# Two-layer decoder: the second feed-forward quantization's scaling moved from POOL and DVE to DVE alone, with its scales read from PSUM

**Profiler page.** How to read it: one execution, slowest core, us unless ns; L and a number is a source line. 1 busy time by engine, 2 the same in 40 slices (tenths; PEclk the granted TensorE clock), 3 DMA queues, 4 the chain that set the end, 5 groups by cost and what they waited for, 6 DMA issues and landing times.

```text
span 480.5 us, 6017 instructions
## 1 busy us (share of the span) xinstructions
PE 395.3 (82%) x2048; PEld 309.4 (64%) x2048; DVE 323.6 (67%) x582; ACT 280.0 (58%) x603; POOL 185.0 (38%) x211
## 2 busy tenths in 40 slices
PE   2839898687688878999997899596798688999995
PEld 1617777565476555887775777475586466877884
DVE  3398925998859976573349544898869896646620
ACT  2322353666478456566664369854497647684476
POOL 4241521706544472541224232606446454810032
PEclk9969989898789898999999999978889999999998
DMA  5992010001000000000010000000000000000002
GB/s 147 250 299 87 0 45 1 1 1 44 0 1 0 1 1 0 1 1 1 0 46 0 1 1 18 26 2 1 0 1 0 0 2 1 1 0 1 1 0 89
DMA packets 17373, 12.91 MB, mean 27 GB/s; under 512 B 6759, under 2 KB 16320, under 8 KB 17344
## 3 DMA queue, kind: packets, MB, share of 16 engines
q1 hardware_dynamic: 16880, 12.32, 8.3%
q10 hardware_dynamic: 144, 0.20, 0.7%
q0 software_dynamic: 320, 0.02, 0.1%
HBM read 10.23 MB, written 2.10 MB: 26 GB/s over the span
## 4 chain that ended last, share of the span: by engine, by line
PE 38%; DVE 35%; ACT 12%; issue 6%; POOL 4%; DMA 3%; SPq 1%; POOLq 0%; ACTq 0%; DVEq 0%
PE bank L608 7%; PE bank L643 7%; DVE arena L1445 4%; DVE arena L1362 4%; PE bank L770 4%; PE bank L752 4%; DVE arena L1442 3%; PE bank L590 3%; PE bank L700 3%; DVE colmax L1408 3%; ACT xn L850 3%; PE bank L624 2%; DVE pad L1416 2%; PE bank L760 2%; DVE arena L1462 2%
## 5 line engine op out<-in xcount | busy, mean ns | idle before, releaser
L1037 POOL TENSOR_TENSOR rstd<-vareps,halfneg 128x2 f32<-128x2 f32 x48 | 35.2, 733 | 181.6 <-ACT xn L850 164.8
L1475 DVE TENSOR_REDUCE smax<-bank 128x8 f32<-128x512 f32 x32 | 22.0, 687 | 31.0 <-PE bank L752 30.9
L624 PE MATMUL bank<-W_out_sb,arena 128*128 128x256 f32 x128 | 31.7, 399 | 8.5 <-ACT arena L974 5.2
L990 ACT ACTIVATE arena<-arena 128x512 f32<-128x512 f32 x32 | 20.0, 625 | 25.6 <-DVE arena L1480 25.6
L624 PEld LDWEIGHTS bank<-W_out_sb,arena 128*128 128x128 f32 x128 | 24.4, 196 | 16.0 <-ACT arena L974 8.1
L752 PE MATMUL bank<-kbd,arena 128*128 128x512 f32 x64 | 34.5, 624 | 0.0
L1416 DVE SCALAR_TENSOR_TENSOR pad<-bank,fcs,pad 128x511 f32<-128x511 f32 x32 | 23.8, 745 | 14.6 <-ACT pad L942 14.6
L1462 DVE SCALAR_TENSOR_TENSOR arena<-pad,acs,arena 128x512 f32<-128x512 f32 x32 | 28.9, 906 | 6.4 <-POOL arena L1120 6.0
L770 PEld LDWEIGHTS bank<-vbd,arena 128*128 128x128 f32 x256 | 31.4, 192 | 2.4 <-DVE arena L1489 1.5
L770 PE MATMUL bank<-vbd,arena 128*128 128x34 f32 x256 | 31.4, 269 | 0.8 <-DVE arena L1489 0.7
L942 ACT ACTIVATE pad<-bank,fc,fcs 128x512 f32<-128x512 f32 x32 | 24.9, 778 | 9.1 <-PE bank L700 6.7
(11 more groups left out here) (208 smaller groups left out, 1113.1 us busy)
## 6 DMA issues: line engine op xcount, KB each, us to landing
xin<-in_x_dram SPq DMA_DIRECT2D x4, 512.0 KB, 3.7
arena<-in_L_ffn_w_dram SPq DMA_DIRECT2D x2, 1024.0 KB, 8.9
out_dram<-arena SPq DMA_DIRECT2D x8, 256.0 KB, 2.2
pad<-in_L_attn_W_in_dram SPq DMA_DIRECT2D x2, 512.0 KB, 6.3
arena<-in_L_attn_w_in_dram SPq DMA_DIRECT2D x2, 256.0 KB, 4.3
arena<-in_L_xattn_W_dram SPq DMA_DIRECT2D x1, 512.0 KB, 3.9
W_out_sb<-in_L_attn_W_out_dram SPq DMA_DIRECT2D x1, 512.0 KB, 6.2
arena<-in_dft_dram SPq DMA_DIRECT2D x2, 256.0 KB, 5.7
```

Source lines behind the costliest of these rows:

```text
L624: last = pe.matmul(p[tt // 2][:, tt % 2 * D:(tt % 2 + 1) * D], lhs[:, k, tt * P:(tt + 1) * P], weights[:, k, :], start=row is None and k = ...
L1037: done(pool.tensor_tensor(rstd[s][:, 2 * h:2 * h + 2], vareps[s][:, 2 * h:2 * h + 2], halfneg[:, 0:2], ALU.pow), "rstd", s)
```

**Starting point.**

| what | value |
|---|---|
| time, median of 3 runs | 480.55 us (479.9 to 480.75) |
| the profiled execution's own time | 482.32 us |
| its span in the profile | 480.5 us |
| busy PE / DVE / ACT / POOL | 395.3 / 323.6 / 280.0 / 185.0 us |
| mean granted clock of TensorE, share of full speed | 0.94 |
| chain that ended last, by engine | PE 38%, DVE 35%, ACT 12%, issue 6%, POOL 4% |
| of it, DVE rounding (L1445) and DVE scaling (L1442) | 4% and 3% |

**Task.**

```python
def act_quant(x):                       # per token
    scale = 127.0 / jnp.clip(jnp.max(jnp.abs(x), axis=-1, keepdims=True), 1e-05)
    return jnp.clip(jnp.round(x * scale), -128, 127) / scale

h = bit_linear(x, w1)                   # 256 -> 1024, quantized input and ternary weights
h = depthwise_conv1d(h.transpose(0, 2, 1), conv_w, conv_b)   # 3 taps along the tokens
h = jax.nn.silu(h.transpose(0, 2, 1))
out = bit_linear(h, w2)                 # act_quant(h), then 1024 -> 256
```

**Patch.** DVE multiplies all eight tiles and takes the scales straight from the PSUM bank. POOL's four multiplications and ACT's copy are gone, and with them the signal "scaled". DVE's steps are laid out so that tile m is multiplied before tile m - 1 is rounded. The bank is given back by DVE's last multiplication instead of ACT's copy. All four engines get new merge strings (each cut to its first line here).

```diff
-POOL_SCALES = (1, 3, 5, 7)
...
-    "scaled": len(POOL_SCALES),
...
 MERGE = {
     "pe":
-        "111000101001010010001111111111110000101011001111001000111011001111000000010111100110010001100000"
+        "100000111010100101001111111111110100011111100001000101110110011011000000001111100111100000100000"
...
     "act":
-        "101100001010000011111000000000011001010111110001001000000100000000000111011111111010101000010111"
+        "000001101000100111111000000101001101110010011000010100000000000101100100011111101101010101101010"
...
     "dve":
-        "100011001100100001010100110101110011101111000000001100101001110101010010000001011000100110011101"
+        "000100000110001110100101111111100101001101100011110000101110001001010001101010010100110100010000"
...
     "pool":
-        "000000110100100000001011110111110001101111011000000000000000001111111111111111111111000000000000"
+        "010000011000010001011001111111101111100000000010000100000011111111111111111100000000000000001110"
...
@@ ACT
-                p = side.full("scale")
-                read_by(s, "scale", act.activation(colmax[s][:, 1, :], p[:], ACT.Copy))
-                yield
                 yield from normalise_shifted(3, xn[s])
...
@@ POOL
-                side.read("scale")
-                for m in POOL_SCALES:
-                    done(pool.tensor_tensor(hid[s][:, m, :], hid[s][:, m, :], colmax[s][:, 1, :], ALU.mult),
-                         "scaled", s)
                     yield
                 yield from power(3)
...
@@ DVE
-                side.read("scale")
-                for m in range(KM):
-                    if m in POOL_SCALES:
-                        side.wait("scaled", POOL_SCALES.index(m) + 1)
-                    else:
-                        n = st(vec.tensor_tensor(hid[s][:, m, :], hid[s][:, m, :], colmax[s][:, 1, :], ALU.mult))
-                        yield
-                        wt(n)
-                    done(vec.tensor_scalar(hq[s][:, m, :], hid[s][:, m, :], MAGIC, -MAGIC, ALU.add, ALU.add), "hq", s)
-                    yield
+                p = side.full("scale")
+                n = {}
+                for m in range(KM + 1):
+                    if m < KM - 1:
+                        n[m] = st(vec.tensor_tensor(hid[s][:, m, :], hid[s][:, m, :], p[:], ALU.mult))
+                        yield
+                    if m == KM - 1:
+                        read_by(s, "scale", vec.tensor_tensor(hid[s][:, m, :], hid[s][:, m, :], p[:], ALU.mult))
+                        yield
+                    if m >= 1:
+                        if m - 1 < KM - 1:
+                            wt(n[m - 1])
+                        else:
+                            side.read("scale")
+                        done(vec.tensor_scalar(hq[s][:, m - 1, :], hid[s][:, m - 1, :], MAGIC, -MAGIC,
+                                               ALU.add, ALU.add), "hq", s)
+                        yield
                 wt(scaled)
```

More of the change, by code:

```diff
@@ L104 @@
     "pe":
-        "111000101001010010001111111111110000101011001111001000111011001111000000010111100110010001100000"
-        "001100010110101110100001010011110111101100001100001011110000000111000011101101000011111011001100"
-        "011101000111101000111010011111011001111100111100000000111101011000010100100000110001001111101100"
-        "00100100111111101001111000101111010110011011110010111110011111011110111001001111",
+        "100000111010100101001111111111110100011111100001000101110110011011000000001111100111100000100000"
@@ L109 @@
+        "001100000011111111000001100011110001000111010010101000000011110010011100001111101011111010010111"
+        "101011111100001111000110110101010001111101011100000110001111110011000000000001010110000101111100"
+        "00100100111111001100001111000111110101101110111001001111101110110111111101001111",
     "act":
-        "101100001010000011111000000000011001010111110001001000000100000000000111011111111010101000010111"
-        "111010011011011111010101000110000100000001011001111110011101011111110010101110011100001000011100"
@@ L112 @@
-        "000110001000100101110110010000010010101011011010001111110000110111001000100010000001101111111110"
-        "100100010011111101011110111110010001010011100001000000100110011111100111111111110011010110101111"
-        "10011011110101111101001001101101101001111",
-    "dve":
-        "100011001100100001010100110101110011101111000000001100101001110101010010000001011000100110011101"
[L117 to L121, removed]
+        "000001101000100111111000000101001101110010011000010100000000000101100100011111101101010101101010"
@@ new lines @@
+        "111111100101111000100001111000000000001001001111110010011011110110011100100110011100011000100010"
+        "010011001101010101111110101000101011010101010111100101001101010010000000100000000111111111111101"
+        "011111001001001111101110011001100000110100000000000101100111110101011101111011010110111111010111"
+        "11010110111010001110011111110100000111111",
+    "dve":
+        "000100000110001110100101111111100101001101100011110000101110001001010001101010010100110100010000"
+        "000000000000001011011001001011101111111111101001100110010010100110011111111111110111001011101011"
+        "001000011010101101110110011000111110010101001110010011110010110000100101000000001100001011100110"
+        "101000001010100100101010110100000000000011011110001100001111011011111111011011010001000101010100"
+        "111111111111111010001111010100001011111110010011110100111111011101101111100000000000000000000000"
+        "0000000000000000000111111111111111111111111111111111111111111111",
@@ L122 @@
     "pool":
-        "000000110100100000001011110111110001101111011000000000000000001111111111111111111111000000000000"
-        "0000000000101111111101111111000011111100001000001000000000111111111111111111111100001111000111",
+        "010000011000010001011001111111101111100000000010000100000011111111111111111100000000000000001110"
+        "1000100101011111111111111100001000000000000001111111111111111111000011110000000000011111111111",
 }
```

**Outcome.** Run time went down by 0.95%.

| | before | after |
|---|---|---|
| time, median of 20 runs each | 481.6 us (479.83 to 488.12) | 477.49 us (476.11 to 481.73) |
| ratio to before | | 0.9905, 95% interval 0.9883 to 0.9927 |
| the profiled execution, its span | 482.32, 480.5 us | 476.46, 474.6 us |
| mean granted clock of TensorE | 0.94 | 0.956 |

What follows compares the result with a forecast made beforehand. DVE was taken to bound the kernel between token scales and w2 matmuls, held up beside POOL. Saving 2.7 us per batch row, 10.8 over four, some 6 tenths reaching the end (6.5 us), gives 474 us, range 467 to 481.

Steps and rivals of the forecast that it cites:

- DVE bounds the way from the token scales to the w2 product: Token scales to w2 matmuls: DVE is the bound, 10.6 us in the third feed-forward, much of it standing still beside POOL.
- the prediction's sum: New scaling stretch on DVE: 8 x 0.61 + 8 x 0.38 = 7.9 us, without a wait on POOL.
- 2.7 us less in each batch row: Scaling stretch before the w2 product: 7.9 us against 10.6, saved in each of four batch rows.
- What a PSUM operand costs: DVE's multiplications: reading a PSUM bank costs no more than SBUF, 0.69 us as for the attention's subtraction.
- The term that was mis-sized: Scaling stretch: dropping ACT's copy of the scales takes 0.61 us off the chain.
- the 10.8 us: Scaling stretches of all four batch rows: total saving at 2.7 us each, before overlap.
- 6 tenths of 10.8 us: Whole kernel: the estimated share of the scaling saving that reaches the end, 6.5 us.
- The reason given: Overlap of two batch rows: TensorE partly has the other row's work, so shorter scaling there moves a wait, not the end.
- what the rows can't size: Every engine's queue: the new orders can add or take a few microseconds more.
- 484 us as the price: In-order queues: a waiting step ahead of the other slot's work loses over 6 us; chance of slower 0.15.

**Why the prediction was right, and where its terms were off.**

**The main cause of the outcome is the new scaling, not the new orders.** With the new scaling in the old orders the kernel took 475.74 us, 0.9848 of the time before (0.9803 to 0.9892); the full change gives 0.9905 (0.9883 to 0.9927). With the old scaling in the new orders (its steps set in at places that were chosen for it) it took 1.0146 of it. The orders add nothing that these runs can show; the two intervals touch, so whether they cost a few tenths of a per cent stays open.

**What bounded the stretch.** The prediction said that DVE bounds the way from the token scales to the w2 product and is held up beside POOL: one multiplication took 1.81 us beside POOL and 0.61 without. That was right. With DVE doing all eight multiplications from the PSUM bank in the old orders, the third stretch, from the first multiplication (before: from the start of ACT's copy) to the end of the last rounding, takes 7.55 us; the prediction's sum was 7.9, and before it was 10.6 us with ACT's copy.

The step from there to "2.7 us less in each batch row" did not hold in the change as it was made:

| us, by batch row in order of time | 1 | 2 | 3 | 4 |
|---|---|---|---|---|
| stretch, kernel before | 12.4 | 12.5 | 10.6 | 11.1 |
| stretch, the change as made | 9.5 | 9.7 | 12.2 | 11.4 |
| stretch, new scaling in the old orders | 10.5 | 10.8 | 7.6 | 8.6 |
| from this row's token maximum to the next one's (the last: to the end), kernel before | 57.0 | 159.8 | 53.6 | 98.8 |
| the same, new scaling in the old orders | 54.4 | 158.7 | 50.7 | 98.8 |
| the same, POOL's part gone but ACT's copy kept, in the old orders | 56.2 | 160.2 | 53.3 | 98.8 |

(The token maximum is the DVE reduction that ends the search for each token's maximum, taken at its start.) As made, the four stretches are 3.8 us shorter together, not 10.8: in the new orders the eighth multiplication of the third row comes 5.5 us behind the seventh, and the last rounding of the fourth row 3.4 us behind the last multiplication. In the old orders they are 9.2 us shorter. So the total came out near the forecast without each term of its sum being right.

**What a PSUM operand costs.** The prediction priced it like an operand from SBUF, 0.69 us; 32 multiplications took 0.67 to 0.68 on the mean. It missed that such a multiplication also does not meet POOL. With POOL set to work beside the new scaling, multiplications stayed at 0.67 us while roundings went from 0.42 to 1.22 and 0.66; with the scales read from SBUF instead, single multiplications beside POOL took 1.53 us, and power operations of POOL 2.13 to 3.40 us instead of 0.69. The Trainium skill, "SBUF — State Buffer", section "Who interferes with whom", says that DVE instructions with two SBUF inputs contend with GpSimd instructions that read SBUF, that those with at most one, outside the two-port modes, do not, and that whoever issues second waits for the other's whole instruction. The traces agree, with the figures just named, and show a longer wait: POOL's operation sat out several DVE instructions and ended 0.55 us behind the last of them.

**The term that was mis-sized is ACT's copy, with the SBUF operand that it makes.** The prediction took the copy as 0.61 us of the chain in each batch row, 2.4 us over four, and gave the rest of the 10.8 us to POOL's leaving. Measured in the old orders: with POOL's part gone and the copy kept, 0.9949 (0.992 to 0.9979), about 2.5 us won; with the copy gone too and the scales read from PSUM, 0.9848, some 5 us more (the difference of the ratios times 483 us, the kernel before on those two chips; each ratio is to the kernel before on its own chip). So this was the larger part, twice its 2.4 us.

Where it goes can be read from the traces of the two kernels, one execution each (with the copy the slowest of its twelve runs, 481.76 us). With the copy kept, DVE's gapless series of multiplications from SBUF and roundings held a small power operation of POOL, which the other slot needs, for 3.40 us in the first row and 2.13 in the third; without the copy none of the 48 took over 0.80 us. Such operations hold 12.5 us of the chain with the copy and 7.0 without, a difference about as large as the whole price. In the second row a normalisation step of POOL took 1.01 us instead of 0.47 beside the first such multiplications. TensorE stood still for it for 1.15 us instead of 0.61, and in that wait its granted clock fell to 0.50 (1.2 GHz) until 177.2 us, where without the copy it stayed at 1.0 (2.4 GHz).

The copy also stood in ACT's queue. In the third row it waited for its bank, and the other slot's normalisation, ready, stood behind it: that began 2.4 us after the token maximum with the copy and 0.5 us after it without. In the second and fourth rows there was no such delay, and in the first one of 0.65 us. The first matmul of the other slot's w1 product came 17.0 us after the third maximum with the copy, 14.8 us without, and 17.8 us in the kernel before. That the delay in ACT's queue cost any of this is not shown: POOL's operation would by the pattern of the first row have ended behind DVE's series all the same. No run keeps the copy and reads from PSUM, so the split between the copy itself and the SBUF operand is read from the traces and not shown by an experiment.

**What of it reaches the end.** The prediction took 6 tenths of 10.8 us, 6.5 us, as an estimate. The scaling alone brought 0.0152 of 483 us, 7.3 us, and the change as it was made 4.6 us. It is not 6 tenths of each row: by the table, with the scaling alone the way to the next token maximum is 2.6, 1.2 and 2.9 us shorter behind the first three rows, and behind the fourth nothing is won, though the stretch there is 2.6 us shorter. The reason given, that the other row's work takes over, fits the fourth row: with the scaling alone the chain runs there through TensorE and not through the scaling. In the third, where it runs through DVE's scaling and rounding without a gap, the whole gain arrived.

**The granted clock** of TensorE is a rival for a part. Its median was 0.937 in the runs of the kernel before that have it on record, 0.9395 with the scaling alone and 0.944 in the change as made. If a stretch at half clock costs at most half its length, these medians stand for at most some 1.2 of the 7.3 us of the scaling alone and some 3.4 of the 4.6 us of the change as made (estimates). So the clock can't be what the scaling alone won by; for the change as made its part was not taken apart.

**The new orders** were named as what the rows can't size, and 484 us as the price if they turn out badly. They did not, but they won nothing either that can be shown. ACT loads its function tables 13 times in them and 8 times before, 1.28 us each; two of the 13 lie on the chain, as did two of the 8. Putting the old orders back behind the fourth token maximum left the time as it was (0.9898).

**What to carry to other kernels.**

Where an operand lies has a price beyond the copy that puts it there. In this kernel the copy to SBUF takes 0.6 us in each row, but keeping it cost some 5 us, and the traces put most of that on the second engine, held up by the first engine's reads. When DVE and POOL work side by side, look for an operand that DVE can read from PSUM: the multiplications then kept 0.67 us beside POOL and POOL's operations 0.7 to 1.0, while DVE's roundings were still held up.

A stretch that gets shorter is won only where the chain runs through it: in the fourth row here 2.6 us shorter brought nothing. And an instruction that waits at the head of an in-order queue holds what stands ready behind it (1.9 us in one row here); whether that costs anything depends on what the held work meets next.

**What the runs showed of the hardware.**

POOL is slowed by DVE, too, and not only DVE by POOL. A power operation of 128x2 numbers, 0.69 us by itself, took 2.13, 2.86 and 3.40 us when it began in a gapless DVE series of multiplications with two SBUF operands and roundings, and ended 0.55 us behind an instruction of that series each time. Beside the same series with one operand in PSUM it took 0.69 to 0.98 us.
